# Moving one gather of 64 per head from GpSimd to SyncE and ScalarE, row by row

### What does this kernel compute?

```python
kv_scores, indices = _pk(x, Wq_pk, pk_keys)          # [b, n, 8, 16]
offsets = jnp.arange(HEADS, dtype=indices.dtype) * NUM_KV
ind = indices + offsets[None, None, :, None]
k = jnp.einsum('bnhk,bnhkd->bnhd', kv_scores, keys_table[ind])
v = jnp.einsum('bnhk,bnhkd->bnhd', kv_scores, values_table[ind])
sim = jnp.einsum('bihd,bjhd->bhij', q, k)
...
attn = jax.nn.softmax(sim, axis=-1)
out = jnp.einsum('bhij,bjhd->bhid', attn, v)
```

### Which lines change?

The sixteenth pick of each head's fourth tile (slot 63) is left out of GpSimd's gathers. Its 128 indices are copied into one partition, 96 for SyncE and 32 for ScalarE. Each of these engines loads them into registers, SyncE in three pieces of 32 and ScalarE in two of 16, and starts one DMA of one table row (1 KB) for each, into `last_rows`, which has two halves for heads in turn. SyncE's loads and stores for the batches now stand between the pieces of a batch's first head; ScalarE's pieces stand before the copies of the second and third tile. TensorE waits for the 128 rows ahead of the last matmul of the fourth tile.

```diff
+LAST = NT * TOPK - 1
+CHUNK = 32
+SP_CHUNKS = 3
+ACT_CHUNK = 16
+ACT_FIRST = SP_CHUNKS * CHUNK
...
-        rows = sb("rows", [P, RING * GROUP, 2 * D])
+        rows = sb("rows", [P, LAST, 2 * D])
+        last_rows = sb("last_rows", [P, 2, 2 * D])
+        last_i = sb("last_i", [1, 2, ACT_FIRST], U32)
+        act_i = sb("act_i", [1, 2, P - ACT_FIRST], U32)
...
+            def last_indices(H, par):
+                sp.wait_ge(row_ready, NT * (H + 1))
+                sp.sem_inc(turn_sp, 1)
+                sp.dma_start(last_i[0:1, par, :], row_i[0:ACT_FIRST, par, NT - 1, TOPK - 1:TOPK],
+                             allow_slow_non_contiguous=True).then_inc(last_i_in, 16)
+                sp.wait_ge(last_i_in, 16 * (H + 1))
+                sp.sem_inc(turn_sp, 1)
+                sp.wait_ge(kv_group, RING * H + 1)
+                sp.sem_inc(turn_sp, 1)
+
+            def last_chunk(par, c):
+                _, picks = nc.values_load_multi_w_load_instructions(
+                    last_i[0:1, par, c * CHUNK:(c + 1) * CHUNK], engines=(mybir.EngineType.SP,),
+                    min_val=0, max_val=NKV - 1, skip_runtime_bounds_check_because="picked from NKV rows")
+                for r, pick in enumerate(picks):
+                    p = c * CHUNK + r
+                    sp.dma_start(last_rows[p:p + 1, par, :], table[ds(pick, 1), :]).then_inc(last_in[par], 16)
+
+            def batch(b, first, last):
+                for h in range(NH):
+                    last_indices(NH * b + h, h % 2)
+                    for c in range(SP_CHUNKS):
+                        last_chunk(h % 2, c)
+                        if (h, c) == (0, 0):
+                            if not last:
+                                load_adj(b + 1)
+                            if not first:
+                                store_y(b - 1)
+                        if (h, c) == (0, 1) and not last:
+                            load_x(b + 1)
...
                             for k in range(GROUP):
+                                if GROUP * ring + k == LAST:
+                                    continue
                                 pool.indirect_dma_start(
...
-                        pe.wait_ge(row_in[slot // GROUP], 16 * GROUP * (H + 1))
-                    last = mm(kv_ps[:, 0:2 * D], diag[:, t % 2, k, :], rows[:, slot, :],
+                        pe.wait_ge(row_in[slot // GROUP], 16 * min(GROUP, LAST - slot) * (H + 1))
+                    if slot == LAST:
+                        pe.wait_ge(last_in[par], 16 * P * (pair + 1))
+                    row = last_rows[:, par, :] if slot == LAST else rows[:, slot, :]
+                    last = mm(kv_ps[:, 0:2 * D], diag[:, t % 2, k, :], row,
...
+            def last_chunk(H, par, c):
+                if c == 0:
+                    act.wait_ge(act_i_in, 16 * (H + 1))
+                    act.sem_inc(turn_act, 1)
+                    act.wait_ge(kv_group, RING * H + 1)
+                    act.sem_inc(turn_act, 1)
+                _, picks = nc.values_load_multi_w_load_instructions(
+                    act_i[0:1, par, c * ACT_CHUNK:(c + 1) * ACT_CHUNK], engines=(mybir.EngineType.Activation,),
+                    min_val=0, max_val=NKV - 1, skip_runtime_bounds_check_because="picked from NKV rows")
+                for r, pick in enumerate(picks):
+                    p = ACT_FIRST + c * ACT_CHUNK + r
+                    act.dma_start(last_rows[p:p + 1, par, :], table[ds(pick, 1), :]).then_inc(last_in[par], 16)
...
+                        if t == 0:
+                            last_indices(H, h % 2)
+                        else:
+                            if t < NT - 1:
+                                last_chunk(H, h % 2, t - 1)
                         copy_kv(H, h % 2, t)
```

More of the change, by code:

```diff
@@ L161, in program @@
         PK_BANKS = (0, 3, 5, 7)
-        turn_pool, turn_dve, turn_sp = sem("turn_pool"), sem("turn_dve"), sem("turn_sp")
+        turn_pool, turn_dve, turn_sp, turn_act = sem("turn_pool"), sem("turn_dve"), sem("turn_sp"), sem("turn_act")
         graph_weights_in, weights_in = sem("graph_weights_in"), sem("weights_in")
@@ L187, in program @@
         row_in = [sem(f"row_in{i}") for i in range(RING)]
+        last_i_in, act_i_in = sem("last_i_in"), sem("act_i_in")
+        last_in = [sem(f"last_in{par}") for par in range(2)]
         diag_ready, kv_group, kv_copied = sem("diag_ready"), sem("kv_group"), sem("kv_copied")
@@ L238, in _, with load_adj @@
                 sp.dma_start(dst, src).then_inc(weights_in, 16)
-            def load_front(f):
+            def load_adj(f):
                 sp.wait_ge(adj_used, f)
@@ L243, in load_front, with load_x @@
                 sp.dma_start(adj_sb[:, :, :], adj_v[:, ds(NT * f, NT), :]).then_inc(adj_in, 16)
+            def load_x(f):
                 sp.wait_ge(xb_moved, f)
@@ L253, in store_y @@
                 sp.sem_inc(turn_sp, 1)
-            with sp.Fori(0, B - 1) as b:
-                load_front(b + 1)
-                store_y(b)
+            def last_indices(H, par):
[26 more added lines that the diff above has]
+                            load_x(b + 1)
+            batch(0, True, False)
+            with sp.Fori(1, B - 1) as b:
+                batch(b, False, False)
+            batch(B - 1, False, True)
             for t in range(NT):
@@ L412, in scores, with combine @@
                    pk_w[:, h * 2 * NKEY:(h + 1) * 2 * NKEY], start=True, stop=True).then_inc(sim_ready, 1)
-            def combine(H, par, t):
+            def combine(H, pair, par, t):
                 n = NT * H + t
@@ L522, in batch @@
                             scores(H + 1, (h + 1) % NH, t)
-                        combine(H, h % 2, t)
+                        combine(H, NH // 2 * b + h // 2, h % 2, t)
                         if step is not None:
@@ L626, in copy_kv, with last_indices @@
                 A(kv[:, par, t, :], kv_ps[:, 0:2 * D], ACT.Copy).then_inc(kv_copied, 1)
+            def last_indices(H, par):
+                act.wait_ge(row_ready, NT * (H + 1))
+                act.sem_inc(turn_act, 1)
+                act.dma_start(act_i[0:1, par, :], row_i[ACT_FIRST:P, par, NT - 1, TOPK - 1:TOPK],
+                              allow_slow_non_contiguous=True).then_inc(act_i_in, 16)
+            def last_chunk(H, par, c):
[3 more added lines that the diff above has]
+                    act.wait_ge(kv_group, RING * H + 1)
+                    act.sem_inc(turn_act, 1)
+                _, picks = nc.values_load_multi_w_load_instructions(
[4 more added lines that the diff above has]
+                    act.dma_start(last_rows[p:p + 1, par, :], table[ds(pick, 1), :]).then_inc(last_in[par], 16)
             def row_exp(H, it):
```

### What did one profiled run look like?

One profiled execution on the slowest core, in us unless ns is written; L12 is line 12 of the kernel. 1 busy time (PEld: TensorE's weight loads), 2 busy tenths in 40 slices (PEclk: granted clock), 3 DMA queues, 4 the chain that ended last, 5 costly groups with the idle time before them and its releaser, 6 DMA issues.

```text
span 10423.4 us, 113172 instructions
## 1 busy us (share of the span) xinstructions
PE 7365.8 (71%) x29040; PEld 5616.3 (54%) x29040; DVE 5533.4 (53%) x23699; ACT 4096.4 (39%) x12195; POOL 7774.2 (75%) x8202
## 2 busy tenths in 40 slices
PE   6777767777676776767767677676776767767666
PEld 4555555555555555555555555555555555555544
DVE  5555554555555555555555555555555555555543
ACT  3433433344343433434444344343443444334322
POOL 3777777777777777777777777777777777777777
PEclk8888988888888888988888888888888888888888
DMA  2333333333333333333333333333333333333333
GB/s 77 105 105 111 105 111 105 105 112 105 111 106 112 105 105 111 106 111 105 105 112 105 111 105 105 111 106 111 105 105 112 106 111 105 105 111 106 106 105 100
DMA packets 421129, 1111.26 MB, mean 107 GB/s; under 512 B 132627, under 2 KB 149523, under 8 KB 420116
## 3 DMA queue, kind: packets, MB, share of 16 engines
q0 software_dynamic: 393216, 1074.27, 36.0%
q1 hardware_dynamic: 27284, 29.64, 0.9%
HBM read 1099.19 MB, written 4.19 MB: 106 GB/s over the span
## 4 chain that ended last, share of the span: by engine, by line
POOL 72%; issue 24%; PE 2%; POOLq 1%; DVE 1%; ACT 0%; DMA 0%; SPq 0%; DVEq 0%; ACTq 0%
POOL rows L290 72%; PE bank L423 1%; POOLq L287 0%; DMA rows<-table,row_i 0%; PE bank L369 0%; PE bank L436 0%; POOLq L288 0%; PE bank L401 0%; PE bank L359 0%; POOLq L283 0%; PE bank L371 0%; PE bank L340 0%; ACT prob L633 0%; ACT diag L620 0%; DVE nrow L948 0%
## 5 line engine op out<-in xcount | busy, mean ns | idle before, releaser
L290 POOL DMA_INDIRECT rows<-table,row_i x8192 | 7772.9, 949 | 2630.0 <-issue 2624.5
L423 PE MATMUL bank<-rows,diag 128*128 128x256 f32 x16384 | 4602.3, 446 | 1796.8 <-DMA rows<-table,row_i 1752.2
L423 PEld LDWEIGHTS bank<-rows,diag 128*128 128x128 f32 x16384 | 3709.9, 230 | 2645.8 <-issue 1809.2
L620 ACT ACTIVATE diag<-ident,wgt 128x128 f32<-128x128 f32 x8192 | 2441.2, 389 | 3.4 <-DVE wgt L942 3.4
L626 ACT ACTIVATE kv<-bank 128x256 f32<-128x256 f32 x512 | 195.5, 382 | 4777.5 <-PE bank L423 4777.5
L886 DVE MAX8 half<-bank 128x8 f32<-128x128 f32 x1024 | 253.6, 289 | 2395.6 <-PE bank L411 2384.0
L928 DVE TENSOR_TENSOR pick<-bank,pos 128x864 f32<-128x864 f32 x512 | 541.2, 1057 | 17.6
L931 DVE TENSOR_TENSOR pick<-pick,bank 128x864 f32<-128x864 f32 x512 | 539.3, 1053 | 17.7
L934 DVE TENSOR_REDUCE row_f<-pick 128x16 f32<-128x864 f32 x512 | 539.0, 1053 | 17.7
L436 PE MATMUL bank<-kT,qT 128*128 128x128 f32 (+3 forms) x1024 | 406.5, 481 | 160.4 <-DVE kT L960 160.4
L633 ACT ACTIVATE prob<-bank,nrow 128x128 f32<-128x128 f32 (+3 forms) x512 | 269.8, 527 | 607.7 <-DVE nrow L948 607.7
(11 more groups left out here) (131 smaller groups left out, 7816.3 us busy)
## 6 DMA issues: line engine op xcount, KB each, us to landing
rows<-table,row_i POOLq DMA_INDIRECT x8192
adj_sb<-adjT SPq DMA_DIRECT2D x16, 1024.0 KB, 5.7
xb<-x_in SPq DMA_DIRECT2D x16, 256.0 KB
out<-yb SPq DMA_DIRECT2D x15, 256.0 KB, 3.0
w_sb<-w SPq DMA_DIRECT2D x2, 1024.0 KB
rows<-wpkT SPq DMA_DIRECT2D x1, 512.0 KB
rows<-keysT SPq DMA_DIRECT2D x1, 512.0 KB
wq_sb<-wq SPq DMA_DIRECT2D x1, 512.0 KB
```

The source lines that it names most:

```text
L290: pool.indirect_dma_start(rows[:, GROUP * ring + k, :], None, table, bass.IndirectOffsetOnAxis(ap=row_i[:, par, t, GROUP * g + k:GROUP * g ...
L423: last = mm(kv_ps[:, 0:2 * D], diag[:, t % 2, k, :], rows[:, slot, :], start=(k == 0), stop=(k == TOPK - 1))
L620: last = A(diag[:, t % 2, k, :], ident[:, :], ACT.Copy, scale=wgt[:, par, t, k:k + 1])
```

### How long did it take before?

| quantity | value |
|---|---|
| time, median of 3 runs | 10426.85 us (10426.74 to 10427.49) |
| the profiled execution: its own time | 10425.54 us |
| the profiled execution: span | 10423.4 us |
| granted TensorE clock, mean | 0.862 |
| GpSimd busy | 7774.2 us, 75% |
| TensorE busy | 7365.8 us, 71% |
| VectorE busy | 5533.4 us, 53% |
| ScalarE busy | 4096.4 us, 39% |
| the chain that ended last | GpSimd 72%, issue 24%, TensorE 2% |

### What happened to the run time?

New time over old: 0.9847, so faster.

The changed kernel takes 10266.8 us (median of four runs, 10265.7 to 10269.3) against 10426.8 us before: 0.9847 of the time, with a 95% interval of 0.983 to 0.9864, 160 us less. Its profiled execution took 10265.7 us, with a span of 10263.9 us and a mean granted TensorE clock of 0.861 (0.862 before).

What follows compares the result with a forecast made beforehand. GpSimd's gather issue was taken as the bound: 10426.85 - 160 = 10267 us, plus a few us for SyncE's store waits at batch starts, giving 10272 us, range 10258 to 10370.

Steps and rivals of the forecast that it cites:

- What bounds the kernel: GpSimd's gather issue, 1.2534 us each; taking one of 64 gathers per head off its queue saves 160 us, all on the path.
- The added work is hidden: Beside a head's 79.0 us of gathers: SyncE's 96 rows take 48 to 67 us; ScalarE's pieces, 8 to 11 us each, mostly hidden.
- Plus a few us: Added to the 10267 us sum for heads where SyncE waits for the store at a batch's start.
- Where TensorE's slack went: TensorE waits 1752.2 us for rows, 13.7 us per head; a late ScalarE copy eats this slack, not GpSimd's time.
- The way to the other side: At 0.9 us a row SyncE needs 86 us plus some 3 us per head, over 79: 11550 us; slower given 0.17.

### Why was the prediction right, and where it missed?

**What bounds the kernel: right.** The prediction took GpSimd's issue of gathers for the bound, at 1.2534 us each, with TensorE's waits as slack. Without the gather and with nothing in its place the kernel took 10262.3 us instead of 10427.1; with the gather kept and all the new row DMAs added, it took 10429.1. That is the main cause of the result: 128 gathers less on the queue that sets the time, 128 x 1.2534 = 160.4 us, of which 160 us were measured. The gain is not a balance of two large terms. That the sum came out within 1 us owes something to luck: each gather that is left takes 0.5 ns longer, 4.3 us in all, and an earlier start and a shorter tail give 3.4 us of it back.

**The added work is hidden: right, with its terms mis-sized.** For SyncE it estimated 0.5 to 0.7 us a row, 48 to 67 us for a head, of which the part for registers came from no row of a trace; the trace after shows 0.46 us, 44.2 to 44.5 us. Indices were put at 3 us; it is 4.4 to 5.2 us from the issue of their copy to the first row. Together that is about 49 us of a head's 79, not the 51 to 70 that the estimates made. For ScalarE it estimated 8 to 11 us a piece; the piece read off the timeline took 6.0 us without the loading of its indices, partly beside ScalarE's own work. Even with these errors the work stayed under a head's 79 us, and so the outcome did not turn on them.

**"Plus a few us" for heads where SyncE waits for the store: this step failed.** It put the point at 10272 us; the measured 10266.8 us is the bare sum of 10267, though an interval of some 18 us either way could not by itself rule 5 us out. The trace does: SyncE does wait there, 94.6 us over 15 batches, but its rows come into a tile of their own that stands idle until the fourth tile's last matmul, and that matmul waited 0.0 us in 128 heads. A wait of 8.9 us at most on a queue with some 28 us of rest per head did not delay the matmul. One effect the prediction did not name: the load of the next batch's input, put behind row pieces on the same queue, reached VectorE late, 20.4 us in all, 17.2 of them in the first batch, and the 160 us add up without it.

**Where TensorE's slack went: the price was put on the wrong part.** The prediction said that a late copy on ScalarE would eat TensorE's slack. The slack shrank, from 1752.2 to 1539.1 us. But it shrank to 1540.5 us with the gather left out and no rows fetched at all, and only to 1701.1 us with all the rows fetched and the gather put back. A span that is 160 us shorter, with nearly the same work for TensorE (busy 7386.4 us for 7365.8), would account for most of the 213 us; the rest is not resolved. ScalarE's pieces are not needed to explain it. ScalarE's own "issue" waits, 91.9 us over 20 copies, did not lengthen the kernel by anything that can be measured.

**The way to the other side was a real one, and not near.** The prediction named it: if a row cost 0.9 us, the heads would follow SyncE. With every row of SyncE fetched twice, the second time into a spare tile, each of the 96 rows cost some 0.95 us of its queue (90.8 us a head for all), and the kernel took 12570.9 us in a single run, with 70% of the chain on SyncE. The prediction's formula, 128 x 89 + 160 = 11550 us for 0.9 us a row, left out the batch's first head, some 10 us longer once SyncE sets the pace. The change as made uses about 49 of 79 us, so it stood clear of this by a factor of 1.6.

**What was moved is issue time, not bandwidth.** A gather of 128 rows costs GpSimd's queue 1.25 us; the same 128 rows, 96 on SyncE and 32 on ScalarE, cost 44 us of SyncE's queue and about 12 us of ScalarE's. In queue time this is some 45 times as dear, and it still pays, because the two queues had that time to spare. The DMA engines hardly notice: all queues together took 37.2% of the 16 engines' span before (36.0 + 0.9 + 0.2 + 0.1) and 37.6% after. The Trainium skill, "DMA: Bandwidth & Descriptors", section "Issuing engines are not separate DMA queues", says that DMAs from the several engines run on the same 16 DMA engines and interleave, and that starting them on several engines saves the sequencer's issue time alone. The traces agree, with nearly the same share of the DMA engines and 160 us less time. The same sentence calls that issue time "usually small relative to the DMA itself"; here one gather holds GpSimd's queue for 1.25 us, against 2.7 us from issue to landing (the median in the run without the rows), and 8192 of them fill 10267 us of the 10423, so this kernel is not the usual case.

### What carries over to other kernels?

When one queue issues DMAs back to back for the whole span, an issue moved off it can be worth its full period, as the one in 64 here was, and it may cost the receiving queue dozens of times as much, as long as that stays under the time that this queue has to spare. Reckon the receiver per period of the bound (here 49 us of 79 for each head), give the moved data a buffer of its own, as here, where the matmul that reads it waited 0.0 us, and look at what else that queue carries: it will come later. Beyond that length the price is steep: with every row fetched twice, 96.8 us for a head, the kernel lost 2144 us where the change had won 160.

### What did the runs show of the hardware?

What a one-row DMA with its address in a register costs SyncE's queue, in the view of its line in the changed kernel (min/median/max ns, first and last start):

```profile
L283 SPq FUSED_REGOPS  x12288: 37/37/51, 165.2 to 10216.0; - x199
L283 SPq MOVE last_rows<-table x12288: 29/29/39, 165.3 to 10216.1; - x199
L283 SPq DMA_DIRECT2D last_rows<-table x12288: 219/225/395, 165.3 to 10216.1; - x199
```

The DMA instruction holds the queue for 0.22 us, and the two register instructions for 0.07 us; the pitch from row to row inside a piece of 32, in the run with every row fetched twice, is 13.28 / 32 = 0.41 us, so that 0.12 us of it have no name in the trace. Loading 32 indices into registers took 2.3 us between pieces of that run. Before the change a loop-addressed DMA of a whole tile (256 KB or 1 MB) had taken 0.37 to 0.40 us of the same queue, so a row of 1 KB with its register work takes about as long to issue as a tile.

GpSimd's gather is not wholly constant: its mean was 949 ns before and after, and 952 ns in the profiled executions of the kernel without the rows and of the one with the gather put back, which ran 24 to 28 us above their medians; 8192 x 3 ns are 25 us. What made it slower in those executions the traces do not show.
